# Edges, maxima, sums and checks reordered between VectorE, ScalarE and GpSimd in a two-layer graph kernel

### What does this kernel compute?

```python
# layer 0: only adj == 1 occurs
e0 = leaky(einsum('bid,bjd->bij', x * a0[:, 0], x))         # leak 0.2
alpha = sigmoid(where(adj == 1, e0, -max))
x = layernorm(x + einsum('bij,bjd->bid', alpha, x) + bias)
# layer 1: 4 heads of 64
Wh = (x @ W).reshape(B, N, 4, 64)
e = leaky_relu(e_src[:, :, None] + e_dst[:, None], 0.2)
alpha = softmax(where(adj > 0, e, -1e9), axis=2)
x = layernorm(x + elu(einsum('bijh,bjhf->bihf', alpha, Wh)))
```

### What was edited?

In the first batch VectorE builds the near edges of tiles 4 to 6 and the far edges of tiles 1 to 3 that ScalarE built; the first `leak` goes ahead of the first `mask_own`, the scores of tile 3 wait for its maximum only, and ScalarE copies the low x before the high half of tile 1. In the second batch the low half of tile 0 is made by VectorE from `alpha + 1 - high` (GpSimd made it, from a sum that ScalarE stored first); the sum of each tile but the last is taken out of PSUM ahead of the leak and the mask of that step; two of the adjacency checks run later. The low half of the next x is split in four pieces in head 3 (it was one piece at the end of head 2). The squared norms of W are made by four products with one column each (two with 256).

```diff
+    FAR_BY_VECTOR = 3
+        def late_edges_of(b):
+            return LATE_EDGES if later(b) else LATE_EDGES[-1:]
...
+        def low_made(b, t):
+            return b * (RT - 1) + min(b, 1) + t + (0 if later(b) else 1)
... GpSimd
-                elif part == 3:
+                elif part == 3 and b == 0:
                     split_alpha(b, 0)
... ScalarE, squash
-                if t >= 2:
-                    act.wait_ge(alpha_ready, b * RT + t - 1)
+                if t == 2 and later(b):
+                    act.wait_ge(first_low, b)
+                elif t >= 2:
+                    act.wait_ge(alpha_ready, low_made(b, t - 2))
... ScalarE, high_alpha
-                if later(b):
+                if later(b) and t == 0:
+                    nc.scalar.activation(high, own, ACT.Identity, bias=ones[:, 0:1]).then_inc(alpha_high, 1)
+                elif later(b):
... ScalarE, prepare
-                        for t in LATE_EDGES:
+                        for t in late_edges_of(b):
                             late_edge(b, t)
-                        far_edge(1)
... ScalarE, main
-                    high_alpha(b, t - 1)
                     if b == 0 and t == 2:
                         copy_x_low(0)
                         copy_x_low(1)
+                    high_alpha(b, t - 1)
...
-                    if b == 0 and t in (2, 3):
-                        for far in range(2, 5) if t == 2 else range(5, RT):
+                    if b == 0 and t in (3, 4):
+                        for far in range(FAR_BY_VECTOR + 1, 6) if t == 3 else range(6, RT):
                             far_edge(far)
...
                     elif closing(b):
-                        check_adj(t - 4)
+                        if t >= 6:
+                            check_adj(t - 6)
...
-                for t in range(RT - 4, RT - 2):
+                for t in range(2 if closing(b) else RT - 4, RT - 2):
                     check_adj(t)
... TensorE, square_norms
-                for c in range(KT):
-                    last = nc.tensor.matmul(ps[:, 4, 0:D], ones[:], W_sq[:, c, 0:D], start=(c == 0), stop=(c == KT - 1))
+                for k in range(KT):
+                    for c in range(KT):
+                        last = nc.tensor.matmul(ps[:, 4, k:k + 1], W_sq[:, c, k * P:(k + 1) * P], ones[:, 0:1], ...
... TensorE, score
+                elif b == 0 and t == 3:
+                    pe.wait_ge(first_banks_free, 1)
... VectorE, leak
                 last = nc.vector.tensor_tensor(own, own, score_banks(t)[:, 0:width], ALU.max)
+                if b == 0 and t == 1:
+                    last.then_inc(first_banks_free, 1)
... VectorE
+            def build_far(t):
+                dve.wait_ge(far_adj_in[group_of(t)], 16)
+                nc.vector.tensor_scalar(edge[:, t, HN:N], adj_cols[:, t, HN:N], 1.0, None, ALU.is_equal).then_inc(far_built, 1)
+            def low_first(b):
+                dve.wait_ge(alpha_high, b * RT + 1)
+                nc.vector.scalar_tensor_tensor(alpha_parts[:, 0, 1, :], alpha[:, 0, :], 1.0, alpha_parts[:, 0, 0, :], ALU.add, ALU.subtract
+                                               ).then_inc(first_low, 1)
...
                 elif later(b):
                     leak(b, 1)
+                    low_first(b)
...
-                def take_sum(t):
-                    add_last(t)
+                def free_sum(t):
+                    finish_last(("added", t))
                     if t == 0:
                         dve.wait_ge(x_rows_in, b * 16 + 16)
                     dve.wait_ge(summed, b * RT + t + 1)
                     nc.vector.scalar_tensor_tensor(x1_rows[:, t, :], ps[:, 6 + t % 2, 0:D], 0.5, x_rows[:, t, :],
                                                    ALU.mult, ALU.add).then_inc(sum_taken, 1)
+                def take_sum(t):
+                    if b == 0 or t == RT - 1:
+                        free_sum(t)
+                    add_last(t)
                     dve.drain()
... VectorE, main
+                if b == 0:
+                    build_far(1)
+                    leak(b, 1)
                 mask_own(b, 0)
                 if b == 0:
-                    leak(b, 1)
                     mask_turned(0)
...
+                    if s >= 3 and later(b):
+                        free_sum(s - 3)
+                    if b == 0 and s + 1 <= FAR_BY_VECTOR:
+                        build_far(s + 1)
                     if s + 1 < RT:
                         leak(b, s + 1)
...
-                    if b + 1 < B and h == 2 and t == 7:
-                        split_next_x()
+                    if b + 1 < B and h == 3 and t < 4:
+                        split_next_x(t)
... finish
+                elif stage == "added":
+                    dve.wait_ge(relu_added, b * 4 + 1 + t // (RT // 4))
                 elif stage == "add":
-                    if t % (RT // 4) == 0:
-                        dve.wait_ge(relu_added, b * 4 + 1 + t // (RT // 4))
```

More of the change, by code:

```diff
@@ L281, in fast_path @@
         far_edges = sem("far_edges")
+        far_built = sem("far_built")
+        first_low = sem("first_low")
+        first_banks_free = sem("first_banks_free")
         adj_checked = sem("adj_checked")
@@ L357, in later, with late_until, early_until @@
             return b >= 1
+        def late_edges_of(b):
+            return LATE_EDGES if later(b) else LATE_EDGES[-1:]
+        def late_until(b):
+            return sum(len(late_edges_of(done)) for done in range(b))
+        def early_until(b):
+            return b * RT - late_until(b)
+        def low_made(b, t):
+            return b * (RT - 1) + min(b, 1) + t + (0 if later(b) else 1)
         def nothing(*_):
@@ L405, in load_rest @@
                     if later(b):
-                        if t in LATE_EDGES:
-                            sp.wait_ge(late_edges, (b - 1) * len(LATE_EDGES) + LATE_EDGES.index(t) + 1)
-                        else:
-                            sp.wait_ge(edge_built, (b - 1) * (RT - len(LATE_EDGES)) + t + 1)
-                        if t >= 1:
-                            sp.wait_ge(far_edges, t)
+                        if t in late_edges_of(b - 1):
+                            sp.wait_ge(late_edges, late_until(b - 1) + late_edges_of(b - 1).index(t) + 1)
+                        else:
+                            sp.wait_ge(edge_built, early_until(b - 1) + t + 1)
+                        if t > FAR_BY_VECTOR:
+                            sp.wait_ge(far_edges, t - FAR_BY_VECTOR)
+                        elif t >= 1:
+                            sp.wait_ge(far_built, t)
                         sp.wait_ge(adj_checked, b * RT - RT + t + 1)
@@ L885, in square_norms @@
                 pe.wait_ge(masked, RT - 1)
-                for c in range(KT):
-                    last = nc.tensor.matmul(ps[:, 4, 0:D], ones[:], W_sq[:, c, 0:D], start=(c == 0), stop=(c == KT - 1))
+                for k in range(KT):
+                    for c in range(KT):
+                        last = nc.tensor.matmul(ps[:, 4, k:k + 1], W_sq[:, c, k * P:(k + 1) * P], ones[:, 0:1],
+                                                start=(c == 0 and k == 0), stop=(c == KT - 1 and k == KT - 1), skip_group_check=True)
                 last.then_inc(norms_ready, 1)
@@ L979, in turn @@
                 def turn(t):
-                    pe.wait_ge(alpha_ready, b * RT + t + 1)
+                    if later(b) and t == 0:
+                        pe.wait_ge(first_low, b)
+                    else:
+                        pe.wait_ge(alpha_ready, low_made(b, t))
                     if b == 0 and t == 1:
@@ L1187, in extend_weights @@
                 dve.wait_ge(norms_ready, 1)
-                nc.vector.reduce_max(worst[:, CHECK_AT[5]:CHECK_AT[5] + 1], ps[:, 4, 0:D], AX_X).then_inc(norms_taken, 1)
+                nc.vector.reduce_max(worst[:, CHECK_AT[5]:CHECK_AT[5] + 1], ps[:, 4, 0:KT], AX_X).then_inc(norms_taken, 1)
                 dve.wait_ge(wa_ready, 1)
@@ L1211, in build_edges @@
                 for t in range(RT):
-                    if t not in LATE_EDGES:
+                    if t not in late_edges_of(b):
                         build_edge(b, t)
+            def build_far(t):
+                dve.wait_ge(far_adj_in[group_of(t)], 16)
+                nc.vector.tensor_scalar(edge[:, t, HN:N], adj_cols[:, t, HN:N], 1.0, None, ALU.is_equal).then_inc(far_built, 1)
             def leak_first(half):
@@ L1235, in leak @@
                 last.then_inc(leaked, 1)
+            def low_first(b):
+                dve.wait_ge(alpha_high, b * RT + 1)
+                nc.vector.scalar_tensor_tensor(alpha_parts[:, 0, 1, :], alpha[:, 0, :], 1.0, alpha_parts[:, 0, 0, :], ALU.add, ALU.subtract
+                                               ).then_inc(first_low, 1)
             def mask_own(b, t):
                 width = N - t * P
-                dve.wait_ge(alpha_ready, b * RT + t + 1)
-                if b == 0 and t >= 1:
-                    dve.wait_ge(far_edges, t)
```

(21 more changed lines are left out.)

### What does the profiler show before the change?

How to read it: one execution, slowest core, us unless ns; L and a number is a source line. 1 busy time by engine, 2 the same in 40 slices (tenths; PEclk the granted TensorE clock), 3 DMA queues, 4 the chain that set the end, 5 groups by cost and what they waited for, 6 DMA issues and landing times.

```text
span 240.4 us, 7307 instructions; the slowest of 8 cores (239.1 to 240.4 us)
## 1 busy us (share of the span) xinstructions
PE 204.1 (85%) x3006; PEld 177.7 (74%) x3006; DVE 197.9 (82%) x457; ACT 184.0 (77%) x280; POOL 62.0 (26%) x90
## 2 busy tenths in 40 slices
PE   8696989998989899979979869997999999799000
PEld 8253779996659799979857649886789999799000
DVE  1896689978699999999977599986599999989870
ACT  2779999795569998958899975977589999791130
POOL 2323356474000000000073785634000022220040
PEclk9997999999999999999999979999999999999855
DMA  6999204103992000003000000010200000000023
GB/s 141 297 305 315 85 1 131 47 4 97 329 292 74 3 3 3 3 3 90 5 0 3 0 0 3 0 61 30 87 5 1 3 3 5 0 4 5 0 77 106
DMA packets 7522, 15.76 MB, mean 66 GB/s; under 512 B 795, under 2 KB 3132, under 8 KB 7228
## 3 DMA queue, kind: packets, MB, share of 16 engines
q1 hardware_dynamic: 7340, 15.24, 20.5%
q10 hardware_dynamic: 144, 0.00, 0.0%
HBM read 13.15 MB, written 2.10 MB: 63 GB/s over the span
## 4 chain that ended last, share of the span: by engine, by line
PE 35%; DVE 18%; ACT 17%; issue 12%; DVEq 7%; ACTq 3%; DMA 3%; POOL 2%; POOLq 1%; SPq 0%
PE ps L1012 13%; PE ps L1123 9%; ACT alpha L815 6%; PE ps L1039 3%; DVE weights L1422 3%; PE ps L1127 3%; DMA x_cols<-in_xT_halves 3%; PE ps L972 2%; DVEq L1521 2%; ACT ps L639 1%; ACT alpha L638 1%; ACT edge L665 1%; PE ps L1026 1%; DVE alpha L1231 1%; ACTq L718 1%
## 5 line engine op out<-in xcount | busy, mean ns | idle before, releaser
L1123 PE MATMUL ps<-step_rhs,weights 128*128 128x130 f16 x1024 | 82.6, 219 | 3.8 <-DVE weights L1422 3.6
L1123 PEld LDWEIGHTS ps<-step_rhs,weights 128*128 128x128 f16 x1024 | 63.6, 97 | 5.0 <-DVE weights L1422 2.4
L815 ACT ACTIVATE alpha<-weights,dst_steep 128x1024 bf16<-128x1024 f32 x58 | 62.7, 1138 | 5.9 <-DVE weights L1422 5.1
L1127 PE MATMUL ps<-edge_rhs,edge 128*128 128x65 f16 x768 | 67.1, 193 | 0.0
L1127 PEld LDWEIGHTS ps<-edge_rhs,edge 128*128 128x128 f16 x768 | 58.9, 97 | 0.0
L1012 PE MATMUL ps<-x_parts,weights 128*128 128x256 f16 x384 | 46.1, 279 | 2.5 <-DVE x_rows L1308 2.5
L1012 PEld LDWEIGHTS ps<-x_parts,weights 128*128 128x128 f16 x384 | 37.9, 100 | 7.6 <-issue 2.8
L510 POOL TENSOR_TENSOR values<-alpha,values 128x896 f16<-128x896 f32 (+7 forms) x15 | 19.0, 1268 | 84.4 <-ACT alpha L653 70.8
L1422 DVE TENSOR_TENSOR weights<-alpha,edge 128x1024 f16<-128x1024 bf16 x58 | 39.6, 708 | 0.6 <-ACT alpha L815 0.6
L716 ACT ACTIVATE step_rhs<-adj_cols,minus_one 128x1024 f16<-128x1024 int32 x15 | 17.1, 1140 | 0.4
L1243 DVE TENSOR_TENSOR weights<-values,edge 128x2048 f16<-128x2048 f16 (+7 forms) x16 | 12.9, 807 | 3.2 <-POOL values L510 2.1
(11 more groups left out here) (190 smaller groups left out, 384.9 us busy)
## 6 DMA issues: line engine op xcount, KB each, us to landing
adj_cols<-in_adjT SPq DMA_DIRECT2D x9, 512.0 KB, 9.7
adj_cols<-in_adjT_halves SPq DMA_DIRECT2D x6, 512.0 KB, 12.3
x_cols<-in_xT_halves SPq DMA_DIRECT2D x4, 512.0 KB, 5.1
x_rows<-in_x_tiles SPq DMA_DIRECT2D x2, 1024.0 KB, 11.3
out<-prod_leak SPq DMA_DIRECT2D x2, 512.0 KB, 3.3
out<-x_rows SPq DMA_DIRECT2D x4, 256.0 KB, 2.6
adj_cols<-in_adjT_halves SPq DMA_DIRECT2D x2, 256.0 KB, 10.7
W_ext<-in_W SPq DMA_DIRECT2D x1, 256.0 KB, 13.4
```

The costliest lines, as they stand in the source:

```text
L815: nc.scalar.activation(above[:, k % RING, :], src_all[:, h, :], ACT.Relu, bias=dst_steep[:, t, h:h + 1], scale=STEEP).then_inc(above_ready, 1)
L1123: last = nc.tensor.matmul(bank[:, at:at + 2 * F1], step[:, n % STEPS, own], step_rhs[:, part, j, h, :], start=(h >= 1 and i % 3 == 0 and j ...
L1127: last = nc.tensor.matmul(bank[:, at + F1:at + 2 * F1], edge[:, j, own], edge_rhs[:, part, j, h, :], start=False, stop=(j == RT - 1 and pa ...
```

### How long did it take before?

| | |
|---|---|
| time, median of 3 runs | 242.42 us (242.31 to 242.49) |
| the profiled execution's own time | 242.2 us |
| its span, slowest core | 240.4 us (cores 239.1 to 240.4) |
| mean granted TensorE clock of that core | 0.957 |
| busy: TensorE, VectorE, ScalarE, GpSimd | 204.1, 197.9, 184.0, 62.0 us |
| first batch / second batch | about 0 to 120 us / 115 to 240 us |

### What did the forecast say?

The prediction saw most worth in the second batch's opening, chiefly TensorE's wait for VectorE's sum of tile 0: 242.4 - 0.8 - 3.6 + 1.3 - 0.3 = 239.0 us, likely between 236.8 and 241.4.

### Faster or slower?

Slower: a run takes 1.2% more time than it did.

The changed kernel takes 245.19 us (median of 4 runs, 244.96 to 245.99) against 242.39 us before (4 runs): a ratio of 1.0121 with a 95% interval of 1.0098 to 1.0145. It is 2.8 us slower. The profiled execution took 244.96 us, with a span of 243.2 us on the slowest core, core 5 (before: core 3).

A forecast was written before the change was run, and what follows sets the result against it.

The forecast's parts named there:

- the first batch's opening: Tile 2's maximum stands behind tile 1's mask, which waits 1.98 us for GpSimd; 0.3 us of that counted as saved.
- the take-back: Second batch: VectorE's work per tile does not shrink and late checks fill ScalarE as x1 arrives; 1.3 us added back.
- the early sums: Second batch, tile 0's sum taken ahead of the leak: TensorE's wait and about 1.7 us of slow products go, 3.6 us.
- The low half on VectorE: Change of batches, tile 0: 1.13 us taken from ScalarE, the later side, brings late edges and tile 2's tanh forward; 0.8 us.
- x in pieces: Removes a TensorE wait of 1.51 us, but VectorE has the same work before the next batch's edges; counted 0.
- The opposite outcome: More opening edges delay VectorE's first leak, late checks hold up x1, second batch's gain lost: 243.3 us; slower, chance 0.07.

### Why was the prediction wrong?

Forecast was 239.0 us, 3.4 us faster; measured was 245.19 us, 2.8 us slower. The main cause is the order of ScalarE's range checks of the adjacency in the second batch, two of which the change moved from inside the loop over the row tiles to the queue behind it: with the old order alone put back the changed kernel took 242.15 us, and with the new order alone put into the kernel before, that kernel took 245.59 us against 242.47 us. The two moved checks cost 3.0 to 3.1 us. With the first batch's opening put back as well the kernel took 240.28 us: the rest of the change gains 2.2 us, and these two parts cost 4.9 us.

**The step that failed** is the take-back: the prediction saw that the moved checks meet the arrival of x1 (layer 0's result, which ScalarE copies for layer 1), and allowed 1.3 us for that and for VectorE's unchanged work together. It took this as a discount on the gain of the early sums, and did not lay the checks end to end. The trace before had what was needed: ScalarE waited 1.20 us for TensorE ahead of the first copy of x1, and a check needs 1.33 us (1.13 to 1.15 us, the reading of the sum, and the issue between them). That alone gives 2.66 - 1.20 = 1.46 us late at an unchanged pace of the loop, and all of the 2.66 us if x1 comes earlier, as was forecast; with the two checks left out altogether that copy came 2.65 us sooner than with them in the queue, counted from the first lifted step of layer 1. A gain upstream cannot pass an engine that is full until later than before.

**What no term had** is that the checks spaced the loop. With the same two checks left out altogether the changed kernel took 243.37 us, 1.2 us more than with them inside the loop at tiles 4 and 5. Without a check ahead of it, ScalarE's high half of tile 4 ends earlier, GpSimd starts the subtraction that makes its low half 0.09 us ahead of VectorE's addition for the previous batch, and that addition takes 1.37 instead of 0.41 us; VectorE's mask of tile 4, which then runs beside GpSimd too, takes 1.30 instead of 0.68 us. Together they hold up the copy of x1 by 1.6 us. The Trainium skill, page "SBUF — State Buffer", section "Who interferes with whom", says that a VectorE instruction with two inputs in SBUF contends with a GpSimd instruction that reads SBUF, and that the order of issue decides which of the two blocks. The traces agree: both inputs of the addition are in SBUF, and in four kernels it took 1.37 us where GpSimd was ahead, in four others 0.41 us where GpSimd came some 0.05 us after its end.

**The first batch's opening** was forecast at 0.3 us of gain and cost 1.3 us: with it put back (the edges on ScalarE again, the maximum of tile 1 behind the first mask) the changed kernel took 243.91 us. The profile of the changed kernel shows two places. VectorE's six near edges take 3.05 us (three and 1.09 us before), so that the maximum of tile 1, though moved ahead of the mask, starts 3.49 us after the first of them, against 3.27 us before; and ScalarE, which had the far edges of tiles 6 and 7 out of the way early, now has them ahead of the first check, so that the high half of tile 4 starts at 36.36 us, 1.1 us after VectorE has finished its input (34.83 + 0.43 = 35.26 us; before, 0.05 us after):

```profile
17.18 3.05 DVE L1237 TENSOR_SCALAR edge<-adj_cols 128x512 f16<-128x512 int32 x6
...
20.67 1.08 DVE L1264 TENSOR_TENSOR alpha<-alpha,ps 128x896 f32<-128x896 f32 x1
...
34.83 0.43 DVE L1269 TENSOR_SCALAR alpha<-alpha 128x512 f32<-128x512 f32 x1
...
33.96 1.13 ACT L691 ACTIVATE edge<-adj_cols 128x512 f16<-128x512 int32 x2
...
35.00 1.14 ACT L737 ACTIVATE step_rhs<-adj_cols,minus_one 128x1024 f16<-128x1024 int32 x1
...
36.36 0.63 ACT L677 ACTIVATE values<-alpha 128x512 f16<-128x512 f32 x1
```

From the first to the seventh sum of that batch the changed kernel needs 16.89 us and the kernel before 16.07 us, and 16.06 us with the opening put back; ahead of the first sum the means over the cores give some 0.3 to 0.8 us more, blurred by the loads, and from the first lifted step to the copy of x1 the opening costs another 0.4 us (91.58 against 91.20 us), which was not traced. The forecast looked at one wait of VectorE, for GpSimd ahead of the mask of tile 1, and that wait did fall from 1.98 to 0.85 us, but the mask itself starts later for all that was put ahead of it. Which of the two places costs how much was not tried by itself.

**The early sums** were forecast at 3.6 us and are worth 1.2 us: 240.28 us with them, 241.46 us without, both with checks and opening as before. The wait of 1.96 us went, and so did the slow products; what the forecast had wrong is that both would come off the end whole. The slow products that followed the wait (4.12 to 4.45 us) stand on four of the eight cores of the kernel before; on the other four the same wait is followed by products of 2.78 us. And the wait itself is worth less than its length: from the first lifted step to the first copy of x1 the kernel with early sums needs some 86.98 us on seven of its cores (87.55 us on the eighth); the kernel without them needs 87.81 to 87.85 us on four cores where the products ran at full pace and 89.02 or 89.03 us on the three where they were slow. So the gain there is about 0.83 us or 2.05 us. One place where VectorE gives some back is in the profile: it waits 0.83 us for GpSimd ahead of the first early sum. The rest was not traced.

**The low half on VectorE** was forecast at 0.8 us, and ScalarE's tanh of tile 2 did come that much sooner: from the first lifted step to it the kernel with only this part, the narrow norms and x in pieces needs 57.35 us as a median over the cores, the kernel before 58.18 us (the changed kernel 57.73 us). But ScalarE was not the later side for long. Its next operation for the first batch's tail now waits for GpSimd, which multiplies by the inverse sums and waits for VectorE's reciprocal. In the changed kernel:

```profile
127.22 0.79 ACT L658 ACTIVATE alpha<-ps 128x768 f32<-128x768 f32 x1
...
128.13 1.06 POOL L591 TENSOR_TENSOR prod_full<-prod_full,inv_sum 128x512 f32<-128x512 f32 x1 [1.69 <-DVE inv_sum L1610]
...
129.22 1.92 ACT L888 ACTIVATE x_parts<-prod_full 128x2048 f32<-128x2048 f32 x1 [0.51 <-POOL prod_full L591]
```

To that operation the same three kernels need 59.36, 59.60 and 59.74 us: with these three parts alone 0.2 us of the 0.8 us is left, and it is still there at the copy of x1; in the changed kernel, where the opening's 0.4 us falls into the same stretch, none is left.

**x in pieces** was forecast at 0 although TensorE's wait of 1.51 us would go, and it went. Its own worth was not measured; with the low half and the narrow norms it is 1.1 us (242.55 us before, 241.46 us with these three alone), 0.55 us of it from the norms.

**The opposite outcome** that the prediction named, late checks that hold up x1 and a delayed first leak, for 243.3 us, is what happened in its main part, and at 245.19 us, because the queue behind the loop is not all that the moved checks cost. The forecast priced these parts as a discount, and so it gave this outcome a chance of 0.07.

### What carries over to other kernels?

Before work that seems to be filler is moved, lay it end to end in the place where it is to go, against the moment at which that engine is next needed; what does not fit in the idle time there is added to the path. Filler between two steps can also hold two engines apart that get in each other's way, so a place with idle time beside it is not free to be emptied. Price each part of a mixed change by itself, and let no expected gain pay for a cost on another engine: here parts worth 2.2 us were hidden under two that cost 4.9 us.

### What did the runs show that was not expected?

The same wait of TensorE did not have the same price on all cores. In one execution of the kernel before, TensorE waited 1.96 us on core 3 and 1.95 us on core 5; the windows behind the wait (start and end, length, busy us of PE, PEld, DVE, ACT, POOL, granted clock, DMA share, GB/s) are at a mean clock of 0.64 on one, between the two levels of 1.2 and 2.4 GHz, and at full clock on the other:

```profile
140.20:145.00 4.80, 4.75 (x29) 3.64 (x30) 4.56 (x14) 2.57 (x5) 4.66 (x6) 0.64 0.00 0
```

```profile
140.20:145.00 4.80, 4.22 (x42) 3.86 (x43) 4.49 (x13) 3.74 (x10) 4.51 (x6) 1.00 0.00 0
```

The difference reaches the copy of x1: from the first lifted step to it, cores 0 to 3, with slow products, need 89.24 to 89.26 us and cores 4 to 7 need 88.03 to 88.07 us. In the kernel with the checks, the opening and the sums put back the same wait stood on all eight cores, and the slow products on cores 2, 6 and 7. A forecast from the slowest core's trace alone books such a loss as certain.

The narrow norms gave 0.55 us that no term had, between the seventh sum and the first lifted step; every run with them needs 16.66 or 16.67 us there. The shorter maximum, 0.15 instead of 0.41 us, is not all of it. Before, a VectorE operation on 16 columns ran into GpSimd's subtraction, which had started 0.13 us ahead of it, and took 2.03 us:

```profile
53.83 2.13 POOL L469 TENSOR_TENSOR cols_lo<-x_cols,cols_hi 128x1024 f16<-128x1024 f32 x1
...
53.96 2.03 DVE L1195 SCALAR_TENSOR_TENSOR W_lo<-W_ext,W_hi 128x16 f16<-128x16 f32 x1
```

Now it runs 0.13 us ahead of the next subtraction and takes 0.17 us:

```profile
55.46 0.17 DVE L1224 SCALAR_TENSOR_TENSOR W_lo<-W_ext,W_hi 128x16 f16<-128x16 f32 x1
...
55.59 2.13 POOL L487 TENSOR_TENSOR cols_lo<-x_cols,cols_hi 128x1024 f16<-128x1024 f32 x1
```
